# A graph layer's edge network: the linear tenth of the leaky unit as one product, half-row products in two banks, one slot of edge rows

## What was changed

One identity in place of a second activation: leaky(z) = relu(0.9 z) + 0.1 z, and the second part is linear, so 0.1 z W2 = ea (0.1 W1 W2) + 0.1 b1 W2. The matrix 0.1 W1 W2 (`wl_bd`) and the row 0.1 b1 W2 (added to b2) are made on chip before the loop, from W1 transposed, which is one more load. The hidden product and the linear product each take half of the rows (64 of 128), one half of a group for each, in two separate PSUM banks. Edge rows, hidden rows and sums have one slot each, and the orders on TensorE and VectorE and the waits change with that.

```diff
-        w1e_bd = sb("w1e_bd", [P, 2, P])
+        w1e_bd = sb("w1e_bd", [P, P])
+        wl_bd = sb("wl_bd", [P, P])
...
-        ps_h = [ps[:, j, 0:2 * P] for j in range(SLOTS)]
-        ps_e = [ps[:, 2 + j, 0:TILES * D] for j in range(SLOTS)]
-        ps_s = [ps[0:MC, 2 + j, TILES * D:TILES * D + SPAN] for j in range(SLOTS)]
+        ps_h = ps[:, 0:2, 0:P]
+        ps_e = ps[:, 2:4, 0:P]
+        ps_s = ps[0:MC, 0, P:P + SPAN]
...
# sync, load_ahead
-                    sp.wait_ge(h_done, g + 1)
+                    sp.wait_ge(et_done, g + 1)
...
# scalar, leaky
-                z = ps_h[s].rearrange("p (a e) -> p a e", a=2)
-                nc.scalar.activation(hT[:, s, 0, :, :], z, ACT.Relu, bias=b1e_up[:, 0:1], scale=1.0 - SLOPE)
-                nc.scalar.activation(hT[:, s, 1, :, :], z, ACT.Identity, bias=b1e_lo[:, 0:1],
-                                     scale=SLOPE).then_inc(leaky_done, 1)
+                nc.scalar.activation(hT[:, s, :, :], ps_h, ACT.Relu, bias=b1e_up[:, 0:1], scale=1.0 - SLOPE).then_inc(leaky_done, 1)
...
# tensor, before the loop
+            nc.tensor.matmul(ps[:, 7, 0:D], w1e_t[:, :], w2e_bd[0:HE, 0:D], start=True, stop=True)
+            nc.tensor.matmul(ps[0:PARTS, 6, 0:D], b1e_row[:, :], w2e_bd[0:HE, 0:D], start=True, stop=True).then_inc(line_made, 1)
...
             def hidden(g, j, turn):
-                sl = j % SLOTS
                 pe.wait_ge(ea_landed[j], 16 * (turn + 1))
-                wait_from(pe, leaky_done, g - 1)
+                wait_from(pe, leaky_done, g)
                 for a in range(2):
-                    mm = nc.tensor.matmul(ps_h[sl][:, a * P:(a + 1) * P], w1e_bd[:, a, :], ea[:, j, :], start=True, stop=True)
+                    rows = slice(2 * a * FE, 2 * (a + 1) * FE)
+                    mm = nc.tensor.matmul(ps_h[:, a, :], w1e_bd[rows, :], ea[rows, j, :], start=True, stop=True)
                 mm.then_inc(h_done, 1)

-            def edge_rows(g, sl, fast):
-                wait_from(pe, msgs_done, g - 1)
-                if fast:
-                    wait_from(pe, s_added, g - 1)
-                nc.tensor.matmul(ps_e[sl], ones_row[:, :], b2e_rows.rearrange("a k d -> a (k d)"), start=True, stop=False)
+            def edge_rows(g, j):
+                sl = j % SLOTS
+                wait_from(pe, msgs_done, g)
+                for a in range(2):
+                    nc.tensor.matmul(ps_e[:, a, :], ones_row[:, :], b2e_rows[:, 2 * a:2 * a + 2, :].rearrange("p k d -> p (k d)"), start=True, stop=False)
+                for a in range(2):
+                    rows = slice(2 * a * FE, 2 * (a + 1) * FE)
+                    nc.tensor.matmul(ps_e[:, a, :], ea[rows, j, :], wl_bd[rows, :], start=False, stop=False)
                 pe.wait_ge(leaky_done, g + 1)
                 for a in range(2):
-                    for part in range(2):
-                        mm = nc.tensor.matmul(ps_e[sl][:, a * P:(a + 1) * P], hT[:, sl, part, a, :], w2e_bd[:, :],
-                                              start=False, stop=(a == 1 and part == 1))
+                    mm = nc.tensor.matmul(ps_e[:, a, :], hT[:, sl, a, :], w2e_bd[:, :], start=False, stop=True)
                 mm.then_inc(et_done, 1)
...
             def sums(g, sl):
                 pe.wait_ge(msgs_done, g + 1)
-                wait_from(pe, s_added, g - 1)
+                wait_from(pe, s_added, g)
+                pe.wait_ge(leaky_done, (g + 2) if exists(g + 1) else GROUPS)
...
# tensor, the step of group g in the fast branch
-                    if exists(g + 1):
-                        edge_rows(g + 1, nx, True)
                     if last_of(g):
                         adjacency(g, j, turn)
-                        sums(g, sl)
+                        sums(g, j % SLOTS)
                     else:
-                        sums(g, sl)
+                        sums(g, j % SLOTS)
+                        if exists(g + 1):
+                            edge_rows(g + 1, (j + 1) % RING)
                         adjacency(g, j, turn)
                     if exists(g + 2):
+                        pe.wait_ge(s_added, g + 1)
                         hidden(g + 2, (j + 2) % RING, turn + (j + 2) // RING)
...
# vector, the step of group g
                     messages(g, j, turn)
-                    if exists(g + 1):
-                        one_hots(g + 1, (j + 1) % SLOTS)
+                    base = dve.value_load(base_i[0:1, bass.ds(g, 1)], min_val=0, max_val=N - 1)
                     if isinstance(g, int) and g == 0:
                         dve.wait_ge(a_zero, 3)
+                    if exists(g + 1):
+                        one_hots(g + 1, (j + 1) % SLOTS, lambda: add_sums(g, j % SLOTS, base))
...
-                    add_windows(g, j % SLOTS)
+                    add_counts(g, base)
+                    if last_of(g):
+                        add_sums(g, j % SLOTS, base)
```

More of the change, by code:

```diff
@@ L37, in wait_from, with gnn_kernel @@
         eng.wait_ge(sem, count)
-def gnn_kernel(nc, n_edges, x_nat, x_t, src_cols, dst_rows, dst_cols, ea_t, W1n_two, W2n_b1n, b2n, W1e, b1e, W2e, b2e,
+def gnn_kernel(nc, n_edges, x_nat, x_t, src_cols, dst_rows, dst_cols, ea_t, W1n_two, W2n_b1n, b2n, W1e, W1e_t, b1e, W2e, b2e,
                res_w, dp_scale, gamma, beta, W1_t, b1, out):
@@ L128, in gnn_kernel @@
         cols = sb("cols", [P, 64])
-        b1e_sb, b1e_up, b1e_lo, scl, eps_sb, zero_col, unused = (cols[:, i:i + 1] for i in range(7))
+        b1e_sb, b1e_up, spare, scl, eps_sb, zero_col, unused = (cols[:, i:i + 1] for i in range(7))
         rw_bc = cols[:, 8:10]
@@ L165, in gnn_kernel @@
         b2n_bc = eb("b2n_bc", [P, D])
+        w1e_t = eb("w1e_t", [HE, P])
+        b1e_row = eb("b1e_row", [HE, PARTS])
         ident_h = eb("ident_h", [P, P], BF16)
@@ L189, in gnn_kernel @@
         EARLY_BLKS = 8
-        assert 4 * (HALF_COLS + NP + BLKS * D + 2 * SLOTS * GROUP + 2 * GROUPS * TILES + 3 * GROUPS + H + D + 14 * D + 64 + 2 * NCLEAR) <= EARLY_BLKS * AC * 2
+        assert 4 * (HALF_COLS + NP + BLKS * D + 2 * SLOTS * GROUP + 2 * GROUPS * TILES + 3 * GROUPS + H + D + 14 * D + 64 + 2 * NCLEAR + P + 8) <= EARLY_BLKS * AC * 2
         loop = ExitStack()
@@ L198, in gnn_kernel @@
         ea = lb("ea", [P, RING, P])
-        hT = lb("hT", [P, SLOTS, 2, 2, P])
+        hT = lb("hT", [P, SLOTS, 2, P])
         xg = lb("xg", [P, RING, TILES, ROW])
@@ L240, in gnn_kernel @@
         table_written = sem("table_written")
+        line_made = sem("line_made")
         span_found = sem("span_found")
@@ L310, in a_cols @@
             return A[:, b0:b1, c0:c1].bitcast(U32)
-        CONSTS = 16 * 9
+        CONSTS = 16 * 10
         REST = 16 * 7
@@ L410, in _ @@
             for q in range(4):
-                sp.dma_start(w1e_bd[q * FE:(q + 1) * FE, q // 2, (q % 2) * HE:(q % 2 + 1) * HE], W1e).then_inc(consts, 16)
+                sp.dma_start(w1e_bd[q * FE:(q + 1) * FE, (q % 2) * HE:(q % 2 + 1) * HE], W1e).then_inc(consts, 16)
+            sp.dma_start(w1e_t[:, :], W1e_t).then_inc(consts, 16)
             for q in range(2):
@@ L620, in node_stages @@
                 part_two(n)
-            act.wait_ge(bias_ready, 3)
+            act.wait_ge(bias_ready, 2)
             for g in range(SLOTS):
@@ L631, in _ @@
                 act.wait_ge(span_written, 32)
+                act.wait_ge(rows_hot, 16)
                 clear(a_cols(0, EARLY_BLKS, 0, CLEARED * P))
@@ L727, in _ @@
             pe.wait_ge(zeroed, 1)
-            pe.wait_ge(bias_ready, 4)
+            pe.wait_ge(bias_ready, 2)
+            nc.tensor.matmul(ps[:, 7, 0:D], w1e_t[:, :], w2e_bd[0:HE, 0:D], start=True, stop=True)
+            nc.tensor.matmul(ps[0:PARTS, 6, 0:D], b1e_row[:, :], w2e_bd[0:HE, 0:D], start=True, stop=True).then_inc(line_made, 1)
+            pe.wait_ge(bias_ready, 3)
             def hidden(g, j, turn):
+                pe.wait_ge(ea_landed[j], 16 * (turn + 1))
+                wait_from(pe, leaky_done, g)
+                for a in range(2):
+                    rows = slice(2 * a * FE, 2 * (a + 1) * FE)
+                    mm = nc.tensor.matmul(ps_h[:, a, :], w1e_bd[rows, :], ea[rows, j, :], start=True, stop=True)
+                mm.then_inc(h_done, 1)
+            def edge_rows(g, j):
                 sl = j % SLOTS
-                pe.wait_ge(ea_landed[j], 16 * (turn + 1))
-                wait_from(pe, leaky_done, g - 1)
+                wait_from(pe, msgs_done, g)
                 for a in range(2):
-                    mm = nc.tensor.matmul(ps_h[sl][:, a * P:(a + 1) * P], w1e_bd[:, a, :], ea[:, j, :], start=True, stop=True)
-                mm.then_inc(h_done, 1)
-            def edge_rows(g, sl, fast):
-                wait_from(pe, msgs_done, g - 1)
-                if fast:
-                    wait_from(pe, s_added, g - 1)
-                nc.tensor.matmul(ps_e[sl], ones_row[:, :], b2e_rows.rearrange("a k d -> a (k d)"), start=True, stop=False)
```

(53 more changed lines are left out.)

## What the kernel has to compute

```python
def _mlp2(v, W1, b1, W2, b2):
    h = jax.nn.leaky_relu(v @ W1 + b1, negative_slope=0.1)
    return h @ W2 + b2
x_t = _mlp2(x, W1n, b1n, W2n, b2n)                # 3125 x 64
e_t = _mlp2(edge_attr_32, W1e, b1e, W2e, b2e)     # 103125 x 32 -> 64 -> 64
msgs = x_t[src] * e_t * dp_scale
aggregated = jax.ops.segment_sum(msgs, dst, num_segments=3125)
out = layernorm(x + aggregated * res_w) * gamma + beta
# then layernorm(x + out), and a second layer: mean over neighbours, a linear map, layernorm
```

## The kernel as it stood

| | before |
|---|---|
| time, median of 3 | 1063.53 us (1061.32 to 1064.45) |
| the profiled execution: its time, its span | 1064.96 us, 1063.2 us |
| TensorE busy | 814.0 us (77%) |
| TensorE weight load busy | 623.9 us |
| VectorE busy | 588.9 us (55%) |
| ScalarE busy | 250.0 us (24%) |
| GpSimd busy | 770.5 us (72%) |
| gathers, L483 | x806, 949 ns each |
| edge rows, L748 | x1616, 302 ns each |
| the relu and the identity, L571 and L572 | x202 each, 474 and 467 ns |
| hidden, L736 | x808, 298 ns each |
| sums, L766, and counts, L759 | x1616, 223 ns; x808, 419 ns |
| chain of waits: TensorE, DMA, GpSimd, VectorE, ScalarE | 41%, 25%, 10%, 8%, 4% |

### Profiler output for the unedited kernel

The page is one execution under the profiler, slowest core; times in us unless marked ns, Lnnn a source line. Parts: engine busy times, 40 slices in busy tenths (PEclk is TensorE's granted clock), DMA queues, the critical chain, the costliest instruction groups (busy, mean ns, idle before and its releaser), DMA issues.

```text
span 1063.2 us, 21837 instructions
## 1 busy us (share of the span) xinstructions
PE 814.0 (77%) x7097; PEld 623.9 (59%) x7097; DVE 588.9 (55%) x1947; ACT 250.0 (24%) x753; POOL 770.5 (72%) x817
## 2 busy tenths in 40 slices
PE   5777767678777677877777887778797777888796
PEld 4565555466555556655555765556675556666685
DVE  5565445555545565544565554565554655556665
ACT  2221221222221232221222222222222222222113
POOL 3777777777777777777777777777777777777760
PEclk9698899989898999897999989989998899978898
DMA  7322222222222222222222222222222222222211
GB/s 165 78 71 69 65 65 70 71 66 66 69 67 65 74 66 68 68 65 66 69 72 65 66 71 65 66 73 67 67 70 69 66 69 66 67 71 69 68 52 35
DMA packets 100256, 73.87 MB, mean 69 GB/s; under 512 B 60389, under 2 KB 86629, under 8 KB 100149
## 3 DMA queue, kind: packets, MB, share of 16 engines
q0 software_dynamic: 25792, 52.87, 17.3%
q1 hardware_dynamic: 71013, 18.34, 7.8%
q10 hardware_dynamic: 3344, 1.28, 0.5%
HBM read 69.97 MB, written 2.44 MB: 68 GB/s over the span
## 4 chain that ended last, share of the span: by engine, by line
PE 41%; DMA 25%; issue 11%; POOL 10%; DVE 8%; ACT 4%; DVEq 1%; POOLq 0%; SPq 0%; ACTq 0%
DMA xg<-xt_table,idx 23%; PE ps L759 16%; POOL xg L483 10%; PE ps L766 10%; PE ps L748 9%; DVE msg L1012 4%; PE ps L736 4%; ACT hT L572 3%; PE ps L810 1%; DVE oh_key L1022 1%; DMA b2n_bc<-b2n 1%; ACT fin_sq L589 1%; PE ps L712 1%; DMA span_dram<-high 0%; PE ps L744 0%
## 5 line engine op out<-in xcount | busy, mean ns | idle before, releaser
L483 POOL DMA_INDIRECT xg<-xt_table,idx x806 | 764.5, 949 | 259.9 <-issue 235.7
L748 PE MATMUL ps<-w2e_bd,hT 128*128 128x128 f32 x1616 | 251.0, 302 | 95.3 <-ACT hT L572 95.0
L748 PEld LDWEIGHTS ps<-w2e_bd,hT 128*128 128x128 f32 x1616 | 210.5, 203 | 133.4 <-ACT hT L572 128.3
L571 ACT ACTIVATE hT<-ps,cols 128x256 f32<-128x256 f32 x202 | 95.8, 474 | 768.0 <-PE ps L736 754.9
L1012 DVE TENSOR_TENSOR msg<-ps,xg 128x256 f32<-128x256 f32 x202 | 85.5, 423 | 306.9 <-DMA xg<-xt_table,idx 275.4
L1022 DVE TENSOR_SCALAR oh_key<-iota_k,keyf 128x500 bf16<-128x500 f16 x808 | 245.1, 364 | 1.7 <-ACT keyf L555 1.6
L759 PE MATMUL ps<-oh_key,xg 128*128 128x500 bf16 x808 | 235.1, 419 | 1.0 <-DVE A L1037 1.0
L766 PE MATMUL ps<-oh_rel,msg 128*65 128x20 f32 x1616 | 140.1, 223 | 104.1 <-DVE msg L1012 103.4
L766 PEld LDWEIGHTS ps<-oh_rel,msg 128*65 128x65 f32 x1616 | 128.5, 152 | 129.3 <-DVE msg L1012 128.8
L1037 DVE TENSOR_TENSOR A<-ps,A 128x500 f32 x202 | 137.2, 679 | 95.7 <-PE ps L759 93.0
L736 PEld LDWEIGHTS ps<-ea,w1e_bd 128*128 128x128 f32 x808 | 138.6, 215 | 42.5 <-issue 17.7
(11 more groups left out here) (93 smaller groups left out, 194.5 us busy)
## 6 DMA issues: line engine op xcount, KB each, us to landing
ea<-ea_t SPq DMA_DIRECT2D x202, 64.0 KB
xg<-xt_table,idx POOLq DMA_INDIRECT x806
idx<-src_cols SPq DMA_DIRECT2D x202, 2.0 KB
xt_table<-ident_h ACTq DMA_DIRECT2D x1, 800.0 KB, 9.3
xt_table<-xt_sb SPq DMA_DIRECT2D x6, 128.0 KB, 2.0
out<-acc SPq DMA_DIRECT2D x5, 128.0 KB
xT<-x_t SPq DMA_DIRECT2D x1, 576.0 KB, 5.3
xb<-x_nat SPq DMA_DIRECT2D x4, 128.0 KB
```

Source lines behind the costliest of these rows:

```text
L483: nc.gpsimd.indirect_dma_start(out=rows[:, j, k, :], out_offset=None, in_=table[:, :], in_offset=bass.IndirectOffsetOnAxis(ap=index[:, j, ...
L571: nc.scalar.activation(hT[:, s, 0, :, :], z, ACT.Relu, bias=b1e_up[:, 0:1], scale=1.0 - SLOPE)
L748: mm = nc.tensor.matmul(ps_e[sl][:, a * P:(a + 1) * P], hT[:, sl, part, a, :], w2e_bd[:, :], start=False, stop=(a == 1 and part == 1))
```

## A guess before measuring

GpSimd's 806 gathers, 1.25 us apart, were taken to set the pace at about 1007 us. The sum was 1063.5 + 1.5 (start stall) - 1.2 (end), about 1063.8 us, with a range of 1059 to 1068.5.

## Measured

Change in run time: +4.4%.

The changed kernel took 1113.97 us (median of 4 runs, 1105.96 to 1121.07) against 1062.78 us for the kernel before, measured beside it (4 runs). The ratio is 1.0444 with a 95% interval of 1.0394 to 1.0494: slower by 4.4%, some 50 us. The profiled run took 1121.07 us, so its sums are some 7 us above the median.

A forecast was written before the change was run, and what follows sets the result against it.

The forecast's parts named there:

- slack nearly everywhere: TensorE in the loop: busy 814 us, 4.0 us per group, against 5.0 us for GpSimd's four gathers, which set the pace.
- at most some tenths of a microsecond: TensorE, per group: little gain expected from two of four f32 products having half the rows, if the half-row products overlap.
- Dropping the second activation: ScalarE, per group: one of two activations goes, about 94 us in all, off the path; no gather starts earlier.
- A stall of 1 to 2 us at the loop's start: Loop start: counts of group 0 end at about 42.3, gather 17 needs them at about 41.5; all later gathers shift.
- The end gives back about 1 us: After the last gather: TensorE lags, and a shorter chain could return up to 2.4 us; about 1 expected.
- One slot and the new order: Loop start: sums now wait for messages, then edge rows and counts follow; a stall of 1 us, perhaps 2 with group 1.

## Looking back

### Why the prediction was wrong

**Main cause.** The half-row products (64 rows instead of 128) hold TensorE's granted clock low: 0.72 to 0.77, against 0.89 to 0.92 before. At 1.2 GHz a group takes TensorE 6.30 us, while GpSimd's four gathers, which set the pace, take 5.0 us. 114 of 202 groups ran slow, with up to 29 in a row that were slow or partly so. The ring of four groups ran out of free slots and the gathers stalled for 50.5 us (2.7 us before). With full-row products and everything else of the change kept, the kernel took 1071.62 us at a clock of 0.85 to 0.88: 42 of the 51 us were gone, and the loss against the kernel before was 0.7% instead of 4.4%.

- **"TensorE was busy 814 us, 4.0 us per group, so there is slack nearly everywhere."** This is the step that failed. 4.0 us was an average at a granted clock of 0.908. The profile before held the other number: at the low clock one group took 6.33 us, over the gathers' 5.0. The slack depended on the clock coming back within two or three groups. The sum had no term for the clock, though the change altered how TensorE's array is used.
- **Four products of 128 columns stay four, two of them with half the rows, and bring "at most some tenths of a microsecond".** The count was short: with the hidden layer there are six such products in a group, and four of them became half-row. As a length the step held: the hidden pair took 0.80 us instead of 1.06 at the low clock, 0.49 instead of 0.60 at the high one, and the slow group 6.30 us instead of 6.54 with full rows. The Trainium skill ("TensorE: Matmul & The Clock Gate", "Part 3: Packing small matmuls — row/col tiling") says that products on distinct row groups run concurrently; this trace agrees in part, with 18 to 25% off the pair's span. The effect on the clock was left out, and it was some forty microseconds.
- **Dropping the second activation lies off the path and brings nothing.** Right: with the linear product in its place, and nothing else of the change, the kernel took 1061.97 us, a ratio of 0.9997 (0.9965 to 1.003). ScalarE's busy time fell by 73 us (250.0 to 176.6) and not by the forecast 94, since the two activations of a group had overlapped a little (each took 0.47 us, the second began 0.38 us after the first).
- **A stall of 1 to 2 us at the loop's start (1.5 in the sum).** It came about as described: the first group's sums, the next edge rows and the first counts ran one after another, and at 47.3 us one step between two gather starts was 2.32 us instead of 1.25. It is 1 us of 50.
- **The end gives back about 1 us (1.2 in the sum).** It did not: from the last gather's start to the end took 34.6 us, 32.9 before. TensorE lagged more and not less: the last counts began 8.4 us after the last gather's start, 5.4 before. The clock was not low there (0.93, 0.89 before).
- **One slot and the new order.** The forecast gave them only the stall at the start. With full rows and the linear product they cost 0.7% (1071.62 us, ratio 1.0036 to 1.0103); with full rows and both activations kept, 1.4% (1079.96 us, 1.0055 to 1.0233). With two slots of edge rows and sums kept, the half-row hidden product alone took the clock down to 0.82 to 0.85, and the stalls stayed at 1.8 us. The large loss was seen only with four half-row products and one slot together. Whether it needs the missing slots, or whether four half-row products would be enough, was not measured.

That the clock follows how much TensorE's array is used, and not only the form of the products, is supported by two runs. One more full-row product in every group raised the clock from about 0.74 to 0.80, and the time went from 1113.97 to 1104.7 us (the ranges overlap, so no gain in time is claimed, but a cost of tens of microseconds is excluded). One more half-row pair raised it to about 0.79 at 1114.25 us. The rule by which the chip decides stays open.

### What to carry to other kernels

Read TensorE's time per group at both clock levels, not the mean, and compare both with what sets the pace. If the time at the low level is over it (6.3 against 5.0 us here), the kernel lives by how soon the clock comes back, and a change to how much of the array the products use can turn a hidden cost into the bound. Half-row products shortened a product pair a little and cost far more through the clock, so look at the granted clock first when such a change disappoints. Taking a buffer slot away was cheap where the clock stayed high (0.7% with full rows); that it is dear at the low clock is likely and was not measured apart.

### What was not expected of the hardware

The clock stayed low while TensorE was nearly always busy. The windows view of a stretch of the changed kernel:

```profile
226.00:238.00 12.00, 10.67 (x52) 6.40 (x51) 5.06 (x16) 2.54 (x5) 7.04 (x9) 0.50 0.26 62
```

10.67 of 12 us are busy, at a clock of 0.50 throughout, with gaps of 0.67 us that the full-row kernel has as well. The kernel before was busy 76% of its 800 us window above at a clock of 0.92, the changed one 88% at 0.71. In these traces a high busy share is therefore no sign of a high clock. The Trainium skill ("TensorE: Matmul & The Clock Gate", "A second HAM failure mode: psum-queue depth-cycling") describes a kernel in which short idle gaps between groups of products make the clock swing between its levels. The swings are in these traces too, in the kernel before (34 low stretches in the clock record) and in the changed one (41); but the gaps are alike in the full-row kernel, so they alone don't account for 0.86 there against 0.74 here.

The start varies by itself. Two windows of the stretch in which the node table is made, before the gathers, first before, then changed (same columns as above):

```profile
5.00:28.00 23.00, 13.93 (x76) 9.49 (x76) 13.43 (x31) 5.48 (x11) 7.23 (x6) 0.86 0.73 166
```

```profile
5.00:28.00 23.00, 17.80 (x66) 12.80 (x65) 10.30 (x21) 4.16 (x7) 1.84 (x2) 0.58 0.58 151
```

In the second the clock was 0.58, and the first gather came 6.6 us later. The changed kernel has one more load there, but that is not the reason: the full-row kernel has it too and started its gathers at 20.34 us. The first gather lay at 20.3 to 21.3 us in five of the eight profiled executions and at 27.9 to 28.5 us in three, among them that of a kernel with no half-row product in its loop. The kernel before shows steps of that size in its times as well: 25 runs on one chip lie 13 at 1060.4 to 1064.3 us and 12 at 1066.5 to 1072.2 us, at nearly the same mean clock (0.904 and 0.898). That the start makes this step is likely, but those runs have no trace.

With one slot and the new order, more gathers take over 1.0 us: 92 of 806 in the full-row kernel, 10 before. Together the gathers took 771.8 us instead of 764.5, which is most of what one slot and the order cost there. In 82% of those 92 a key one-hot on VectorE was running when the gather started, in 19% of the others. But the overlap alone does not do it: before, about as many gathers (201, and 213 in the full-row kernel) started under a key one-hot, and only 2 of them were long. What counts is the moment. Of the gathers that started 0.10 to 0.15 us after the start of a key one-hot, every one took over 1.0 us (53 of 53 in the full-row kernel, 2 of 2 before). Of those that started up to 0.05 us after it, none did (0 of 51, and 0 of 181 before). The change moved the gathers against the one-hots. The Trainium skill ("SBUF — State Buffer", "🔬 SBUF: two separate sides") says that some VectorE operations lock GpSimd out of a port pair that the two share, so that it can't write its DMA descriptors. That long gathers go with the one-hots agrees with it, though most gathers under a one-hot were not longer; no run here took the one-hots away.
